# Layer 1's recurrence products in column tiles, its routing in two halves, two up products moved ahead of the slot sums

## The diff under test

Each query or key product now has 32 columns of weights (16 and padding) and names its tile of the array, `tile_position=(0, 32 b)`; its output is the 32 partitions of batch b. The order of the loops over k and b is swapped. The padded weights are a quarter of the size. VectorE routes tiles 0 to 7 in four pieces between the copies of the logits of tiles 8 to 15, and then tiles 8 to 15; ScalarE makes the exponentials in two halves too, the first after the gates of tile 7. TensorE makes the up products of the first two shared tiles before the slot sums. GpSimd waits for both halves' weights. Some buffers move.

```diff
-        kq = dense1("kq", [P, KD, 2, BATCH, P])
+        kq = dense1("kq", [P, KD, 2, CH])
+        y_pre = dense1("y_pre", [P, 2 * GROUP, D])
...
-            pool.wait_ge(w_done, 3)
+            pool.wait_ge(w_done, 4)
...
             def shared_tiles(base, beside_tile):
                 if base == 0:
                     shared_gate(base)
-                shared_up(base)
+                    shared_up(base)
                 for t in range(NT):
                     if t + 1 < NT and base == 0:
                         shared_gate(base + t + 1)
                     shared_turn(base + t)
-                    if t + 1 < NT:
+                    if t + 1 < NT and (t or base == 0):
                         shared_up(base + t + 1)
                     shared_down(base + t)
...
-                for b in range(BATCH):
-                    for k in range(KD):
-                        mm = pe.matmul(bank[7 - 2 * w].rearrange("p (i s) -> p i s", s=CH), kq[:, k, w, b, :],
+                for k in range(KD):
+                    for b in range(BATCH):
+                        own = slice(CH * b, CH * b + CH)
+                        mm = pe.matmul(bank[7 - 2 * w][own].rearrange("p (i s) -> p i s", s=CH), kq[:, k, w, :],
                                        xn[:, k, :].rearrange("p (i b s) -> p b i s", b=BATCH, s=CH)[:, b],
-                                       start=b == 0 and k == 0, stop=b == BATCH - 1 and k == 1)
+                                       start=k == 0, stop=k == 1, tile_position=(0, CH * b), skip_group_check=True)
...
             recurrence_product(0)
             recurrence_product(1)
+            shared_up(NT)
+            shared_up(NT + 1)
             slot_sums(1)
             shared_tiles(NT, beside_tile1)
...
-            act.wait_ge(score_done, 3)
-            v.activation(pick1[:], score1[:], ACT.Exp).then_inc(softmax_exp, 1)
+                if c % 2 == 1:
+                    tiles = slice(HT * (c // 2), HT * (c // 2) + HT)
+                    act.wait_ge(score_done, 3 + c // 2)
+                    v.activation(pick1[:, tiles], score1[:, tiles], ACT.Exp).then_inc(softmax_exp, 1)
...
-            route1(0)
-            route1(1)
-            route1(2)
+            for t in range(HT):
+                logits1(t)
+            for n in range(HT // 2):
+                route1(0, n)
+                logits1(HT + 2 * n)
+                logits1(HT + 2 * n + 1)
+            for n in range(3):
+                route1(1, n)
             count_up(1)
-            route1(3)
+            route1(1, 3)
             place(1)
```

More of the change, by code:

```diff
@@ L260, in build @@
         ke = dense1("ke", [P, 2, P])
-        KQ_END = SUMS_AT + (KD * SHARED1_W + SC * D + KD * 2 * D) * 4
-        y_pre = region(KQ_END, KQ_END + 8192)("y_pre", [P, 2 * GROUP, D])
         sums_in = region(LATE_AT, RING_AT)
@@ L274, in build @@
         run = late("run", [P, SEQ])
-        wide1 = region(LATE_AT - 8192, LATE_AT)("wide1", [P, 2, NT * G1 * G1])
+        wide1 = region(LATE_AT - 8192, LATE_AT)("wide1", [P, 2, HT * G1 * G1])
         square = region(WIDE_AT, WIDE_AT + 8192)("square", [P, 2 * GROUP, D])
@@ L1639, in group_order @@
                 a, b = (wide1[:, i, :].rearrange("p (t a b) -> p t a b", a=G1, b=G1) for i in range(2))
-                shape = [P, NT, G1, G1]
+                shape = [P, HT, G1, G1]
                 mine = gr.unsqueeze(3).to_broadcast(shape)
@@ L1648, in group_order, with logits1 @@
                 return a
-            def route1(piece):
-                total = tot1[:]
-                two = pick1[:].rearrange("p t (g e) -> p t g e", g=G1)
-                if piece == 0:
[L1654 to L1660, removed]
+            def logits1(t):
+                dve.wait_ge(sh_gate_mm, NT + t + 1)
+                v.tensor_copy(score1[:, t, :], gate_bank(NT + t)[:, SHARED:GATES1]).then_inc(logits_out, 1)
@@ new lines, in route1 @@
+            def route1(h, piece):
+                tiles = slice(HT * h, HT * h + HT)
+                total, scr, pk = tot1[:, tiles], score1[:, tiles], pick1[:, tiles]
+                rp, gr, rk, best = rep1[:, tiles], group1[:, tiles], rank1[:, tiles], top1[:, tiles]
+                chosen = mask1[:, :, tiles].rearrange("p e t -> p t e")
+                two = pk.rearrange("p t (g e) -> p t g e", g=G1)
+                if piece == 0:
+                    dve.wait_ge(logits_out, HT * h + HT)
+                    link(v.tensor_reduce(total[:, :, 0], scr, AX_X, ALU.max))
+                    v.tensor_tensor(scr, scr, total.to_broadcast([P, HT, E1]), ALU.subtract).then_inc(score_done, 1)
@@ L1661, in route1 @@
                 elif piece == 1:
-                    dve.wait_ge(softmax_exp, 1)
-                    link(v.tensor_reduce(total[:, :, 0], pick1[:], AX_X, ALU.add))
+                    dve.wait_ge(softmax_exp, h + 1)
+                    link(v.tensor_reduce(total[:, :, 0], pk, AX_X, ALU.add))
                     link(v.reciprocal(total, total))
-                    link(v.tensor_tensor(pick1[:], pick1[:], total.to_broadcast([P, NT, E1]), ALU.mult))
-                    link(v.tensor_tensor(group1[:], two[:, :, :, 0], two[:, :, :, 1], ALU.max))
@@ L1667, in route1 @@
[L1667 to L1671, removed]
+                    link(v.tensor_tensor(pk, pk, total.to_broadcast([P, HT, E1]), ALU.mult))
@@ L1672, in route1 @@
+                    link(v.tensor_tensor(gr, two[:, :, :, 0], two[:, :, :, 1], ALU.max))
+                    a = group_order(gr)
+                    link(v.tensor_reduce(rk[:, :, 0:G1], a, AX_X, ALU.add))
+                    link(v.tensor_scalar(gr, rk[:, :, 0:G1], float(TOPG1), None, ALU.is_lt))
+                    link(v.tensor_tensor(rp.rearrange("p t (g e) -> p t g e", g=G1), two,
+                                         gr.unsqueeze(3).to_broadcast([P, HT, G1, E1 // G1]), ALU.mult))
                 elif piece == 2:
-                    for t in range(NT):
-                        last = v.max(top1[:, t, :], rep1[:, t, :])
+                    for t in range(HT):
+                        last = v.max(best[:, t, :], rp[:, t, :])
@@ L1675, in route1 @@
                     link(last)
-                    link(v.memset(top1[:, :, TOPK1:8], 3e38))
-                    for t in range(NT):
-                        last = v.match_replace(rank1[:, t, :], top1[:, t, :], rep1[:, t, :], -3e38)
+                    link(v.memset(best[:, :, TOPK1:8], 3e38))
+                    for t in range(HT):
+                        last = v.match_replace(rk[:, t, :], best[:, t, :], rp[:, t, :], -3e38)
                     link(last)
-                    link(v.tensor_tensor(mask1[:].rearrange("p e t -> p t e"), rank1[:], rep1[:], ALU.not_equal))
+                    link(v.tensor_tensor(chosen, rk, rp, ALU.not_equal))
@@ L1681, in route1 @@
                 elif piece == 3:
-                    v.tensor_tensor(tokw[:, :, ROW_W:ROW_W + E1], rep1[:], mask1[:].rearrange("p e t -> p t e"), ALU.mult)\
-                        .then_inc(w_done, 1)
+                    v.tensor_tensor(tokw[:, tiles, ROW_W:ROW_W + E1], rp, chosen, ALU.mult).then_inc(w_done, 1)
             def decays(part_):
@@ L1869, in _shared_down, with _padded_heads @@
     return out
[L1872 to L1877, removed]
+def _padded_heads(a):
+    out = np.zeros((P, KD, 2, CH), np.float32)
+    out[:, :, :, 0:HEAD] = a.reshape(2, HEAD, KD, P).transpose(3, 2, 0, 1)
     return out
@@ L1906 @@
         "sh_dn1": _shared_down(a["L1_ffn_sh_down_w"].T),
-        "w_kq": _by_batch(np.stack([a["L1_attn_Wq"], a["L1_attn_Wk"]])),
+        "w_kq": _padded_heads(np.stack([a["L1_attn_Wq"], a["L1_attn_Wk"]])),
         "w_og": _by_partition(np.concatenate([a["L1_attn_Wog"].T, a["L1_attn_Wig"].T], axis=1)),
```

## The program it belongs to

```python
xn = _layernorm(x)
# recurrence: K = 16, its own query and key products
q = jax.nn.silu(xn @ Wq.T) * K ** (-0.5)
k_sig = jax.nn.sigmoid(xn @ Wk.T)
gf = jax.nn.log_sigmoid(-k_sig)
o = _gla(q, k_sig, xn, gf)                 # S = exp(g) S + k v,  o = q S
go = o @ Wog.T + xn @ Wig.T
attn = o * rsqrt(mean(o * o) + EPS) * g_weight * go * sigmoid(go)
# experts: 8 in 4 groups, the best 2 groups, the best 2 experts of those
scores = jax.nn.softmax(xn @ gate_weight.T)
routed = sum over the chosen e of scores[e] * (silu(xn @ g_e) * (xn @ u_e)) @ d_e
shared = silu(xn @ sh_gate.T) * (xn @ sh_up.T) @ sh_down.T
x = x + attn + routed + shared
```

## Baseline

| what | us |
|---|---|
| time, median of 3 runs (964.21 to 973.15) | 964.5 |
| the profiled execution: span | 962.0 |
| TensorE busy (share of the span) | 831.6 (86%) |
| VectorE busy | 357.7 (37%) |
| ScalarE busy | 315.1 (33%) |
| GpSimd busy | 489.9 (51%) |
| share of the chain that ended last: TensorE, DMA, VectorE | 71%, 8%, 8% |
| between the expert stages, 700 to 730: TensorE busy of 30 | 28.8 |
| 730 to 740: TensorE busy of 10, granted clock | 7.35, 0.83 |

### Profiler output for the unedited kernel

One profiled execution on the slowest core, in us unless ns is written; L12 is line 12 of the kernel. 1 busy time (PEld: TensorE's weight loads), 2 busy tenths in 40 slices (PEclk: granted clock), 3 DMA queues, 4 the chain that ended last, 5 costly groups with the idle time before them and its releaser, 6 DMA issues.

```text
span 962.0 us, 15528 instructions
## 1 busy us (share of the span) xinstructions
PE 831.6 (86%) x3722; PEld 577.0 (60%) x3722; DVE 357.7 (37%) x1065; ACT 315.1 (33%) x846; POOL 489.9 (51%) x383
## 2 busy tenths in 40 slices
PE   2969997868787998999999999991598989999993
PEld 2637764655454665666666666660355766777772
DVE  4642236742122232323233332332525723334445
ACT  4322221113232332333333333330631123444441
POOL 4016777776754564665656666543203715533330
PEclk9889998998899999999999999996699999999997
DMA  9449973358998899998888998897501345533335
GB/s 365 171 178 364 386 243 118 130 186 257 268 243 203 171 207 236 185 185 184 180 185 186 185 185 186 182 236 199 200 1 50 111 124 93 99 61 53 45 99 186
DMA packets 93844, 171.40 MB, mean 178 GB/s; under 512 B 12256, under 2 KB 63072, under 8 KB 91272
## 3 DMA queue, kind: packets, MB, share of 16 engines
q1 hardware_dynamic: 56416, 113.92, 36.8%
q0 software_dynamic: 36768, 54.39, 30.7%
q10 hardware_dynamic: 576, 2.10, 0.6%
HBM read 92.40 MB, written 77.96 MB: 177 GB/s over the span
## 4 chain that ended last, share of the span: by engine, by line
PE 71%; DMA 8%; DVE 8%; SPq 5%; issue 4%; ACT 3%; POOL 2%; ACTq 0%; DVEq 0%; POOLq 0%
PE banks L901 20%; PE banks L927 14%; PE banks L743 4%; PE banks L886 4%; PE banks L723 4%; PE banks L912 4%; DMA xb<-xg 3%; DMA accs<-yb,xb 3%; PE banks L793 3%; PE banks L675 2%; SPq L465 2%; PE banks L712 2%; PE banks L768 2%; PE banks L1039 1%; PE banks L971 1%
## 5 line engine op out<-in xcount | busy, mean ns | idle before, releaser
L598 POOL DMA_INDIRECT accs<-yb,xb x198 | 308.5, 1558 | 278.4 <-ACT yb L1184 225.6
L901 PE MATMUL banks<-wgu,xt 128*128 x636 | 237.2, 467 | 0.3 <-ACT xt L1172 0.3
L1594 DVE SCALAR_TENSOR_TENSOR hid<-sg,xb,banks 128x176 f32<-128x176 f32 x198 | 78.7, 397 | 379.1 <-ACT sg L1178 379.1
L590 POOL DMA_INDIRECT xg<-tok,slot_int x160 | 157.9, 987 | 102.6 <-issue 50.4
L927 PE MATMUL banks<-wd,ht 88*128 88x256 f32 x636 | 182.8, 381 | 1.0 <-DVE ht L1587 1.0
L1172 ACT COPY xt<-banks 128x256 f32<-128x256 f32 x198 | 73.7, 372 | 266.5 <-PE banks L886 266.5
L886 PE MATMUL banks<-cst,xb 128*128 128x128 f32 x396 | 109.9, 279 | 32.1 <-DMA xb<-xg 31.1
L927 PEld LDWEIGHTS banks<-wd,ht 88*128 88x128 f32 x636 | 96.9, 192 | 41.4 <-issue 24.5
L901 PEld LDWEIGHTS banks<-wgu,xt 128*128 128x128 f32 x636 | 97.9, 194 | 36.8 <-issue 21.8
L912 PE MATMUL banks<-cst,hid 128*88 128x128 f32 x396 | 108.3, 274 | 0.0
L886 PEld LDWEIGHTS banks<-cst,xb 128*128 128x128 f32 x396 | 56.2, 143 | 86.5 <-DMA xb<-xg 47.0
(11 more groups left out here) (216 smaller groups left out, 870.8 us busy)
## 6 DMA issues: line engine op xcount, KB each, us to landing
xb<-xg SPq DMA_DIRECT2D x198, 144.5 KB, 3.5
wd<-in_wdn SPq DMA_DIRECT2D x159, 176.0 KB
accs<-zeros SPq DMA_DIRECT2D x16, 544.0 KB, 10.8
xg<-blank_rows SPq DMA_DIRECT2D x7, 1156.0 KB, 18.7
wgu<-in_wgu SPq DMA_DIRECT2D x20, 352.0 KB, 5.2
accs<-yb,xb POOLq DMA_INDIRECT x198, 5.2
wgu<-in_wgu SPq DMA_DIRECT2D x1, 2816.0 KB, 26.6
gu<-in_wgu SPq DMA_DIRECT2D x1, 2816.0 KB
```

Source lines behind the costliest of these rows:

```text
L590: pool.indirect_dma_start(xg[n], bass.IndirectOffsetOnAxis(ap=(slot_int1 if n else slot_int)[:, t, k:k + 1], axis=0), tokw[:, t, :], None) ...
L598: pool.indirect_dma_start(accs[a], bass.IndirectOffsetOnAxis(ap=xb[:, g % RING, ROW_ID:ROW].bitcast(U32), axis=0), yb[:, g % YB_RING, :], ...
L901: mm = pe.matmul(bank[2 + g % 2][:, 0:2 * F0], xt[:, g % 2, k, :], w[:, bass.ds(expert[g], 1), k, :].rearrange("p a n -> p (a n)"), start= ...
L1594: v.scalar_tensor_tensor(out=hb_[:, g % 2, :], in0=sg[:, g % 2, :], scalar=weight, in1=bank[2 + g % 2][:, F0:2 * F0], op0=ALU.mult, op1=AL ...
```

## Timing with the edit

Faster: a run takes 1.1% less time than it did.

| what | before | after |
|---|---|---|
| time, median of 6 runs, us | 966.4 (962.0 to 973.2) | 956.5 (952.6 to 958.1) |
| ratio to before, 95% interval | | 0.989 (0.985 to 0.993) |
| the profiled execution: span, us | 962.0 | 950.7 |
| TensorE busy, us | 831.6 | 820.1 |

What follows compares the result with a forecast made beforehand. TensorE's query and key products were taken as the bound, with routing the limit after the change. Gains of 5.1 + 1.0 + 1.5 = 7.6 us gave 957.0 us, range 952.5 to 964.0.

Steps and rivals of the forecast that it cites:

- the class that had been given 0.22: Whole kernel: faster by over 1%, chance 0.22; within 1% had 0.73, slower by over 1% 0.05.
- The slot sums 5.1 us earlier: Layer 1: with overlapping tiles and routing at half width, slot sums start near 723.7 us instead of 728.84, 5.1 us earlier.
- the limit passes from the products to the routing: Before the slot sums: products end at 719 to 722 us, so VectorE's routing, 6.0 us in place of 8.4, becomes the limit.
- 1.0 us for the early up products: Between first turn and first down product: the 2.51 us up product moves into the wait for placing, counted as 1.0 us.
- 1.5 us for the smaller load: Padded weights shrink from 1024 KB to a quarter; of TensorE's 1.9 us wait for rows behind their load, 1.5 counted.
- The way to the other side: Tiles run one after another, products keep 13.9 us, up products push slot sums back 2.4 us: 966 us; no separate chance.
- between two abreast (7 us) and four (3.5 us): Query and key products of layer 1: overlapping tiles cut their 13.90 us to 3.5 us (four abreast) to 7 us (two).

## Afterwards

### Why the prediction was right

The forecast was 957.0 us against 964.5; measured were 956.5 against 966.4, and the ratio of 0.989 is 10.4 us. The direction held, and the gain was larger than forecast (10.4 us against 7.5). Two terms were off in opposite directions: the early up products gave nothing, and the smaller load gave more. That the two times lie only 0.5 us apart is in part luck, since the median of the kernel before moved up from 964.5 to 966.4 us with three more runs. At 1.1% the gain fell in the class that had been given 0.22, just past the likeliest.

**The main cause.** The column tiles. The 32 passes of the query and key products took 13.90 us one after another and 3.64 us in four tiles side by side, in front of the slot sums on which placing, scatter and shared tiles wait. With the products put back untiled, and their old load with them, the kernel took as long as before (ratio 0.9996), and the stage from the last logits copy to the first chunk of the recurrence was 70.99 us instead of 63.96. With the old load alone put back the kernel took 960.3 us and the stage 63.52, so the tiles are worth 8 us of time and 7.5 of stage beside the other edits. The Trainium skill (TensorE: Matmul & The Clock Gate, section Measured speedup vs the span model) gives 2.38 times for three column tiles. Here four gave 13.90 / 3.64 = 3.8 times, in float32.

**The slot sums 5.1 us earlier: held.** They start 8.13 us after the last logits copy instead of 13.54, 5.4 us earlier. The forecast that the limit passes from the products to the routing held as well: the slot sums wait 2.0 us for the running count. From the last exponential to that count VectorE took 5.6 us where the forecast had 6.0 and the kernel before 8.4. The halved routing is worth 3.5 us of the stage once the tiles are there (67.42 us with the routing in one piece, 63.96 with halves), and by the rows of before it could have brought nothing by itself, because the count was ready 2.7 us before the slot sums could start; no run has it alone.

**1.0 us for the early up products: failed.** The step said that an up product taken out from between the first turn and the first down product shortens the path. With both put back behind the slot sums the stage took 63.49 us, no longer than the 63.96 with the move. What the forecast left out is TensorE's clock. It weighed the low clock only as it stood before the change (3.4 us at half clock, from 734.4 to 737.8 us). In the changed kernel TensorE is without work for 2.0 us ahead of the slot sums, because the products are short. Behind them it is without work for 3.9 us where it was 2.65, because the up product that stood there has moved. The granted clock is at 0.5 from 719.5 to 729.7 us, and the first shared tiles run at half speed. The move does this without the tiles as well: with it and the long products the clock was low for 6.8 us instead of 3.4, and from the slot sums to the first chunk it took 55.09 us, against 55.11 before. With matmuls that nobody reads in both gaps the clock stayed at 1.0 and the stage took 61.31 us: the low clock costs 2.65 us in the changed kernel. That is enough to explain why the 5.4 us at the slot sums are only 4.7 us at the first chunk. The Trainium skill (the same page, section HAM oscillation — how this bites in real kernels) describes a loop in which the work after each wait starts at the low clock. Here that is so for the work behind the 3.9 us (the first down product took 2.93 us, against 1.56 with the gaps filled), but not for the later tiles, which ran at 1.0.

**1.5 us for the smaller load: right in kind, too small.** The load is 64 KB instead of 1024 (the forecast's "a quarter" was a wrong reading of the shapes), and it stood in a stage of layer 0 whose DMA engines are some 90% busy. TensorE waited 1.9 to 3.3 us for token rows behind the old load in three traces and not at all in four traces with the new one. The forecast counted one such wait. It left out what follows a longer one: in the two traces with 3.3 us of waiting TensorE's clock was at half for 3.4 us right behind it, which is 1.7 us more. So the old load cost 1.9, 5.0 and 5.0 us, 4 us in the mean. From the load's issue to the last add of layer 0 the traces with the old load took 5.3 us longer in the mean (291.5 against 286.2 us), where single executions with the small load differ by up to 2.7 us. The device times agree as far as they reach: with the old load alone put back the kernel took 960.3 us instead of 956.5 and its ratio to before went from 0.989 to 0.995, and three more such loads took it to 967.5 us and 0.9985, which is 7.2 us by the medians and 3.3 by the ratios.

**The sum.** 4.7 us in the stage and 2 to 5 us from the load make 7 to 10 us, against 10.4 measured with an interval of 6.6 to 14.3. Two further stretches in which the profiled spans differ go with no part of the change. Between the first and the last logits copy the kernel before took 26.5 us and two of the changed or partly changed kernels 25.6, with 3.4 us at the low clock; the other five, one with the old load four times, took 24.2. Behind the first chunk seven kernels, the one with untiled products among them, took 176.3 to 176.5 us, and only the one trace of the kernel before took 178.05, with 3.4 us at the low clock near its end. Whether other executions of the kernel before lose these 2.4 and 1.7 us too is open, as each kernel has one trace. Windows of before at 940 to 950, and of after at the same place in its end:

```profile
940.00:945.00 5.00, 3.80 (x14) 3.04 (x15) 2.94 (x4) 1.24 (x4) 1.65 (x1) 0.76 0.25 30
945.00:950.00 5.00, 4.11 (x17) 2.98 (x15) 1.68 (x3) 1.23 (x4) 0.00 (x0) 0.90 0.90 304
```

```profile
928.00:932.00 4.00, 2.55 (x14) 1.78 (x12) 1.71 (x3) 1.62 (x5) 1.55 (x1) 1.00 0.22 30
932.00:937.00 5.00, 4.50 (x21) 3.77 (x22) 2.25 (x4) 1.29 (x4) 0.00 (x0) 1.00 0.62 149
```

**The way to the other side** (tiles one after another, 966 us) did not happen, but its size was right: with the products one after another and the old load the kernel took 968.5 us, as long as the kernel before beside it (ratio 0.9996).

### What to carry to other kernels

Products whose output needs only 32 partitions can share the array in column tiles, and their zero padding goes from the load too; look where that load stood, for on busy DMA engines a megabyte costs microseconds in a stage far from the edit. Shortening the engine that leads gives back only the distance to the next wait, so measure that one first, and halve it in the same change if it is near. Where the shortened engine is TensorE, count what the new gaps do to its clock: work moved forward out of a slow stretch only moves the gap. The same holds for a wait elsewhere: the 3.3 us behind the load cost 5.0 with the slow work that followed.

### What the runs showed of the hardware

Four column tiles of 32 columns ran 32 float32 passes of 512 columns in 3.64 us, 0.114 us each, where full-width passes were begun 0.43 us apart. The forecast had left it open between two abreast (7 us) and four (3.5 us). The weight loads of these passes begin in groups of four, 0.43 us apart, so a group of four passes takes the place of one.

```profile
711.14 0.13 PEld L971 LDWEIGHTS banks<-xn,kq 128*32 128x32 f32 x4 [0.30 <-issue]
711.57 0.13 PEld L971 LDWEIGHTS banks<-xn,kq 128*32 128x32 f32 x4 [0.30 <-issue]
```

The low clock in the changed kernel came before any long gap: TensorE was idle for 2.0 us, worked for 1.3 us, and the clock fell at 719.5 us within that work. Then it was idle for 3.9 us, and the clock rose at 729.7 us, after some 6 us of nearly unbroken work at half speed. In the kernel before, one gap of 2.65 us led to 3.4 us of work at half speed. The length of a gap alone doesn't tell: with the old load loaded four times, a wait of 2.9 us was followed by 3.4 us at half clock and a wait of 3.2 us, 20 us later, by none. The same code's stage time varied by 0.4 us between executions (63.52 to 63.96), with the clock low for 10.2 us in each of the three.
